# Softmax maxima subtracted as three bfloat16 parts, and a new order of the weight turns and value copies

## The edit

The row maxima are split into three bfloat16 parts, which lie beside one another in the columns of `nmax`. They are read as the upper halves of float32 words; TensorE turns the 128 columns as bfloat16, ScalarE copies them as bfloat16, and the selection matrix `picks` is bfloat16 too and now selects all three parts with one product (its pattern is made from 20 column places instead of 4). VectorE does four small reductions more for each tile. The turn of the first weight matrix moves from even to odd steps (lag 8 to 9), so that a pair's three turns all lie in odd steps: behind the scores, behind the first half of the weighing, and behind the turned scores. The second half of the weighing now comes behind the turn of the hidden rows. On ScalarE the copy of the values comes first in a step. The small tensors of the hidden rows' exponents get a padded shape of 3 by 6.

```diff
 W_ROUND = 7
 W_BACK2 = 8
 W_CLAMP = 8
-W_TURN0 = 8
+W_TURN0 = 9
 W_TURN1 = 9
 W_TURN2 = 9
 HALVES = 3
+PLACES = 20
 SPARE = 6
 CONSTS = 15
 MASKS = 2
...
         minusb = sb("minusb", [P, P], BF16)
         future_s, future_t, masked_t = (
             hT[:, TILES - SPARE - 3 + i, :].rearrange("p (j c) -> p j c", j=HG) for i in range(3))
-        pick = sb("pick", [P, GROUPS], F32)
-        picks = sb("picks", [P, GROUPS, P], F32)
+        places = sb("places", [P, PLACES], F32)
+        pick = sb("pick", [P, 2, GROUPS], F32)
+        picks = sb("picks", [P, GROUPS, P], BF16)
         tops = sb("tops", [P, 2, HG, GROUPS, 2], F32)
         minus_half = sb("minus_half", [P, 2], F32)
 
...
         kT = sb("kT", [P, 2, GROUPS, P], F32)
         pT = sb("pT", [P, HALVES, 2, GROUPS, P], F32)
         nmax = sb("nmax", [P, 2, HG, HD], F32)
-        nT = sb("nT", [P, P], F32)
+        nT = sb("nT", [P, P], BF16)
         rsum = sb("rsum", [P, 2, HO], F32)
         attn = sb("attn", [P, D], F32)
         h = sb("h", [P, 2, D], F32)
-        amax = sb("amax", [P, NB], F32)
-        powr = sb("powr", [P, NB], I32)
-        inv = sb("inv", [P, 2, NB], I32)
-        fac = sb("fac", [P, 4, NB], BF16)
+        amax = sb("amax", [P, 3, 6], F32)
+        powr = sb("powr", [P, 3, 7], I32)
+        inv = sb("inv", [P, 2, 3, 6], I32)
+        fac = sb("fac", [P, 4, 3, 6], BF16)
+        maxima_of = amax.rearrange("p a b -> p (a b)")[:, 0:NB]
+        powers_of = powr[:, :, 0:6]
+        inv_of = inv.rearrange("p u a b -> p u (a b)")[:, :, 0:NB]
+        fac_of = fac.rearrange("p u a b -> p u (a b)")[:, :, 0:NB]
         z8 = sb("z8", [P, 2, D], FP8)
         zb = sb("zb", [P, 2, D], BF16)
         hq = sb("hq", [P, 2, D], BF16)
...
             def turn_maxima(n):
                 pe.wait_ge(nmax_ready, n + 1)
                 pe.wait_ge(k_copied, min(n + 2, TILES))
-                nc.tensor.transpose(turn[:, 0:P], nmax[:, n % 2, :, :].rearrange("p r c -> p (r c)"),
-                                    ident[:, :]).then_inc(n_turned, 1)
+                upper = nmax[:, n % 2, :, :].rearrange("p r c -> p (r c)").bitcast(BF16)
+                nc.tensor.transpose(turn[:, 0:P // 2].bitcast(BF16),
+                                    upper.rearrange("p (c t) -> p c t", t=2)[:, :, 1],
+                                    identb[:, :]).then_inc(n_turned, 1)
 
             def mask_turned(n):
                 for eye, mask in ((minusb, future_t), (hundredb, masked_t)):
...
                                              hq[:, n % 2, k * P:(k + 1) * P], identb[:, :])
                 mm.then_inc(th_ready, 1)
 
-            steps([(SCORE, scores), at(W_TURN1, turn_weights, 1), (TURN_Q, turn_q), at(WEIGH, weigh, 0),
-                   at(W_TURN2, turn_weights, 2), (TURN_K, turn_k), (SCORE, turned_scores),
-                   (SCORE, turn_maxima), (SCORE, mask_turned), (SCORE, subtract_maxima),
-                   at(WEIGH, weigh, 1), at(W_TURN0, turn_weights, 0), (TURN_H, turn_hidden)])
+            steps([(SCORE, scores), at(W_TURN0, turn_weights, 0), (TURN_Q, turn_q), at(WEIGH, weigh, 0),
+                   at(W_TURN1, turn_weights, 1), (TURN_K, turn_k), (SCORE, turned_scores),
+                   at(W_TURN2, turn_weights, 2), (SCORE, turn_maxima), (SCORE, mask_turned),
+                   (SCORE, subtract_maxima), (TURN_H, turn_hidden), at(WEIGH, weigh, 1)])
 
         @block.scalar
         def _(act):
...
                                  ).then_inc(identb_ready, 1)
             nc.scalar.activation(minusb[:, :], ident[:, :], ACT.Copy, scale=-1.0
                                  ).then_inc(identb_ready, 1)
-            act.wait_ge(pick_ready, 1)
-            nc.scalar.activation(picks[:, :, :], pick[:, :].unsqueeze(2).to_broadcast([P, GROUPS, P]),
+            act.wait_ge(pick_ready, 3)
+            nc.scalar.activation(picks[:, :, :], pick[:, 1, :].unsqueeze(2).to_broadcast([P, GROUPS, P]),
                                  ACT.Copy).then_inc(picks_ready, 1)
 
             def scale_mask(n):
...
             def copy_maxima(n):
                 act.wait_ge(n_turned, n + 1)
                 wait(act, st_done, n)
-                nc.scalar.activation(nT[:, :], turn[:, 0:P], ACT.Copy).then_inc(n_copied, 1)
+                nc.scalar.activation(nT[:, :], turn[:, 0:P // 2].bitcast(BF16), ACT.Copy).then_inc(n_copied, 1)
 
             def exponentials(n):
                 act.wait_ge(st_done, n + 1)
...
                 nc.scalar.activation(to, turnw.rearrange("p (k c) -> p k c", k=NK),
                                      ACT.Copy).then_inc(tw_free, 1)
 
-            steps([(HIDDEN, hidden), at(W_TURN1, copy_weights, 1), (TURN_Q, copy_q),
-                   (NORMALISE, normalise), at(W_TURN2, copy_weights, 2), (TURN_K, copy_k),
-                   (WIDEN_H, widen), (COPY_VALS, copy_values), (TURN_K, scale_mask), (SCORE, copy_maxima), (SCORE, exponentials),
-                   at(W_TURN0, copy_weights, 0), (TURN_H, copy_hidden)])
+            steps([(COPY_VALS, copy_values), (HIDDEN, hidden), at(W_TURN0, copy_weights, 0),
+                   (TURN_Q, copy_q), (NORMALISE, normalise), at(W_TURN1, copy_weights, 1),
+                   (TURN_K, copy_k), (TURN_K, scale_mask), (WIDEN_H, widen), (SCORE, copy_maxima),
+                   at(W_TURN2, copy_weights, 2), (SCORE, exponentials), (TURN_H, copy_hidden)])
 
         @block.gpsimd
         def _(pool):
...
 
         @block.vector
         def _(dve):
+            nc.vector.memset(amax[:, :, :], 0.0).then_inc(edge_ready, 1)
             dve.wait_ge(ident_in, 16)
-            nc.vector.tensor_reduce(pick[:, :],
-                                    ident[:, :].rearrange("p (r c) -> p c r", c=HD)[:, 0:GROUPS, :],
+            nc.vector.tensor_reduce(places[:, :],
+                                    ident[:, :].rearrange("p (r c) -> p c r", c=HD)[:, 0:PLACES, :],
                                     AX, ALU.add).then_inc(pick_ready, 1)
+            dve.wait_ge(pick_ready, 1)
+            place = places[:, :].rearrange("p (s g) -> p s g", g=GROUPS)
+            nc.vector.tensor_tensor(pick[:, 0, :], place[:, 4, :], place[:, 1, :], ALU.subtract
+                                    ).then_inc(pick_ready, 1)
+            dve.wait_ge(pick_ready, 2)
+            nc.vector.tensor_tensor(pick[:, 1, :], pick[:, 0, :], place[:, 3, :], ALU.subtract
+                                    ).then_inc(pick_ready, 1)
 
             def statistics(n):
                 dve.wait_ge(x_in[n % AHEAD], (n // AHEAD + 1) * 16)
...
                 wait(dve, n_turned, n - 1)
                 dve.wait_ge(max_ready, n * 2 + 2)
                 nc.vector.tensor_reduce(nmax[:, u, :, 0:GROUPS], tops[:, u, :, :, :], AX, ALU.min
+                                        ).then_inc(split_steps, 1)
+                nc.vector.tensor_reduce(upper_half(u, 1), tops[:, u, :, :, :], AX, ALU.min, negate=True
+                                        ).then_inc(split_steps, 1)
+
+            def upper_half(u, s):
+
+                half = nmax[:, u, :, s * GROUPS:(s + 1) * GROUPS].bitcast(BF16)
+                return half.rearrange("p r (g t) -> p r g t", t=2)[:, :, :, 1]
+
+            def pairs(u, s):
+
+                both = nmax[:, u, :, s * GROUPS:(s + 2) * GROUPS]
+                return both.rearrange("p r (t g) -> p r g t", t=2)
+
+            def split_maxima(n):
+                u = n % 2
+                dve.wait_ge(split_steps, n * 4 + 2)
+                nc.vector.tensor_reduce(nmax[:, u, :, 2 * GROUPS:3 * GROUPS], pairs(u, 0), AX, ALU.add
+                                        ).then_inc(split_steps, 1)
+                dve.wait_ge(split_steps, n * 4 + 3)
+                rest = nmax[:, u, :, 2 * GROUPS:3 * GROUPS].unsqueeze(3)
+                nc.vector.tensor_reduce(upper_half(u, 3), rest, AX, ALU.min, negate=True
+                                        ).then_inc(split_steps, 1)
+                dve.wait_ge(split_steps, n * 4 + 4)
+                nc.vector.tensor_reduce(nmax[:, u, :, 4 * GROUPS:5 * GROUPS], pairs(u, 2), AX, ALU.add
                                         ).then_inc(nmax_ready, 1)
 
             def reciprocals(n):
...
                                         ).then_inc(wq_ready, 1)
 
             steps([(OUT, reciprocals), (OUT, weigh_outputs), 
-                   (SHIFT2, shifts2), (SCORE, maxima), (SCORE, limit_maxima),
+                   (SHIFT2, shifts2), (SCORE, maxima), (SCORE, limit_maxima), (SCORE, split_maxima),
                    (W_MAXIMA, weight_maxima), (W_FACTORS, weight_factors), (W_CLAMP, clamp_weights), (W_CLAMP, scale_weights),
                    (OUT, statistics2), (STATS, statistics), (OUT, mean_and_variance2),
                    (STATS, mean_and_variance), (HIDDEN, hidden_maxima), (SCALE_H, clamp_hidden),
...
```

More of the change, by code:

```diff
@@ L248, in attention_phase @@
         nmax_ready = sem("nmax_ready")
+        split_steps = sem("split_steps")
         st_done = sem("st_done")
@@ L260, in attention_phase @@
```

(15 more changed lines are left out.)

## The computation

```python
x = x + mha(layernorm(x), ctx, ctx)          # 16 heads of 32, causal, masked scores are -10000
h = q_act(layernorm(x))                      # blocks of 32, shared exponent, 3 mantissa bits
gate, up = h @ q_w(w_gate).T, h @ q_w(w_up).T
x = x + q_act(silu(gate) * up) @ q_w(w_down).T
```

## The kernel as it stood

| what | value |
|---|---|
| median of 3 runs | 771.28 us (769.02 to 772.07) |
| the profiled execution | 771.65 us, span 769.9 us |
| TensorE busy | 709.2 us, 92% |
| VectorE busy | 614.4 us, 80% |
| ScalarE busy | 533.4 us, 69% |
| GpSimd busy | 440.9 us, 57% |
| 60 to 180 us: TensorE, VectorE busy, granted clock | 112.83, 99.13 us of 120, 0.91 |
| 180 to 300 us: TensorE, VectorE busy, granted clock | 111.30, 105.03 us of 120, 0.96 |
| 420 to 760 us (FFN): TensorE, VectorE busy, granted clock | 334.90, 282.87 us of 340, 1.00 |

### Profiler output for the unedited kernel

One profiled execution on the slowest core, in us unless ns is written; L12 is line 12 of the kernel. 1 busy time (PEld: TensorE's weight loads), 2 busy tenths in 40 slices (PEclk: granted clock), 3 DMA queues, 4 the chain that ended last, 5 costly groups with the idle time before them and its releaser, 6 DMA issues. The chain is left out here.

```text
span 769.9 us, 22773 instructions
## 1 busy us (share of the span) xinstructions
PE 709.2 (92%) x8759; PEld 488.1 (63%) x8800; DVE 614.4 (80%) x1425; ACT 533.4 (69%) x887; POOL 440.9 (57%) x451
## 2 busy tenths in 40 slices
PE   3999998999999999899749999999999999999996
PEld 3889887888888788788624444444444444444442
DVE  4568988688988889798558888888888888888886
ACT  4446465666767667675577778777778777777775
POOL 4666798677797777778634444444444444444442
PEclk9989998799999999998659999999999999999999
DMA  5332223232223232211000000000000000000001
GB/s 181 98 99 76 77 73 97 73 98 73 72 81 97 72 99 71 68 44 32 2 1 0 29 15 29 29 28 15 28 29 14 29 28 28 15 29 29 15 28 42
DMA packets 20988, 39.28 MB, mean 51 GB/s; under 512 B 2320, under 2 KB 2448, under 8 KB 20880
## 3 DMA queue, kind: packets, MB, share of 16 engines
q1 hardware_dynamic: 20880, 37.82, 15.0%
HBM read 29.43 MB, written 8.39 MB: 49 GB/s over the span
## 5 line engine op out<-in xcount | busy, mean ns | idle before, releaser
L974 POOL TENSOR_TENSOR fz<-inter,finv 128x512 fp8e4<-128x512 f32 x128 | 151.1, 1181 | 215.2 <-DVE finv L1023 215.2
L956 ACT ACTIVATE fzb<-fz 128x512 bf16<-128x512 fp8e4 x128 | 144.0, 1125 | 0.0
L988 DVE TENSOR_TENSOR inter<-sg,u_ps 128x512 f32<-128x512 f32 x128 | 87.9, 687 | 56.5 <-ACT sg L943 50.2
L912 PE MATMUL g_ps<-gateT,hT 128*128 128x512 bf16 x497 | 130.0, 381 | 2.3 <-PEq L165 1.3
L912 PE MATMUL u_ps<-upT,hT 128*128 128x512 bf16 x499 | 130.4, 381 | 0.7
L963 ACT ACTIVATE iT<-t_ps 128x512 bf16<-128x512 bf16 x128 | 76.4, 597 | 78.4 <-PE t_ps L920 78.4
L930 PE MATMUL y_ps<-downT,iT 128*128 128x512 bf16 x499 | 129.6, 379 | 0.7
L429 PE MATMUL o_ps<-vals,pT 128*128 128x33 f32 x1024 | 127.7, 281 | 2.3 <-issue 2.3
L429 PEld LDWEIGHTS o_ps<-vals,pT 128*128 128x128 f32 x1024 | 124.1, 198 | 6.8 <-issue 3.1
L660 POOL TENSOR_TENSOR wy<-wM,wy 128x512 f32<-128x512 bf16 x48 | 54.5, 1162 | 68.0 <-DVE wM L823 68.0
L516 ACT ACTIVATE pT<-s_ps 128x1024 f32<-128x1024 f32 x64 | 62.0, 1021 | 43.7 <-PE s_ps L416 43.7
(11 more groups left out here) (89 smaller groups left out, 1195.5 us busy)
## 6 DMA issues: line engine op xcount, KB each, us to landing
x<-x_dram SPq DMA_DIRECT2D x32, 256.0 KB, 2.7
ctx<-ctx_dram SPq DMA_DIRECT2D x32, 256.0 KB, 2.9
out_dram<-y SPq DMA_DIRECT2D x32, 256.0 KB, 2.0
wraw<-w_gate_dram SPq DMA_DIRECT2D x16, 256.0 KB, 3.4
wraw<-w_up_dram SPq DMA_DIRECT2D x16, 256.0 KB, 3.8
wraw<-w_down_dram SPq DMA_DIRECT2D x16, 256.0 KB, 4.5
ident<-identity_dram SPq DMA_DIRECT2D x1, 64.0 KB, 1.8
```

The source lines that it names most:

```text
L912: mm = nc.tensor.matmul(to[:, s, :], hT[:, tile, k * P:(k + 1) * P], w[:, k, cols], start=(k == 0), stop=(k == NK - 1))
L956: nc.scalar.activation(blocks_last(zb[:, s, :]), z8[:, c % 3, :].rearrange("p (b j) -> p j b", b=NB), ACT.Copy).then_inc(zb_ready, 1)
L974: nc.gpsimd.tensor_tensor(z8[:, c % 3, :].rearrange("p (b j) -> p b j", b=NB), inter[:, s, :].rearrange("p (b j) -> p b j", b=NB), inv[:, ...
L988: nc.vector.tensor_tensor(inter[:, s, :], sg[:, s, :], u_ps[:, s, :], ALU.mult).then_inc(inter_ready, 1)
```

## Expected

VectorE and TensorE were both taken as near their limit in the attention phase, VectorE never idle in even steps. A saving of 0.3 us a pair over 16 pairs, 5 us, gave 766.5 us, range 757 to 780 us.

## Timing with the edit

Slower: a run takes 1.5% more time than it did.

The changed kernel takes 783.95 us, median of 4 runs (780.98 to 787.02), against 771.59 us for the kernel before on the same chip (median of 4 runs): ratio 1.0154, 95% interval 1.011 to 1.0198. The profiled execution took 782.56 us, with a span of 780.8 us.

The account below looks back on a forecast made before the run.

Parts of the forecast that it names:

- the products shrink by 0.77 us a tile: TensorE, attention phase: sixteen subtraction products fall from 1.18 us in float32 to 0.41 us with bfloat16, 0.77 us a tile.
- the vanished waits: TensorE, attention phase: waits for the turned maxima's copy (0.33 us a tile) and gate copy (0.78 us a pair) mostly go.
- VectorE gets 0.8 us a tile more: VectorE, attention phase: four more small reductions of 0.19 us, three dependent, add about 0.8 us a tile, 1.6 a pair.
- a pair saves at most the old VectorE wait less the new work, 2.1 - 1.6 = 0.5 us: Attention phase, pair of tiles: VectorE's 2.1 us wait for TensorE less 1.6 us new work caps the saving; 0.3 taken.
- the even steps pay the new work in full: Even steps, with the weights' clamp and scale: VectorE is never idle, so its 0.8 us a tile is paid in full.
- the new work was to fit into a wait: Odd steps, where most of VectorE's 2.1 us a pair of waiting lies: the reductions' 0.8 us a tile fits in.
- The way to the other side: Odd steps: TensorE, after waiting, gets low clock more often; 0.5 to 1 us a pair lost, 780 us; slower 0.27.

## Review

### Why the prediction was wrong

The forecast was 766.5 us, range 757 to 780; 783.95 us was measured, outside the range and on the other side. The main cause of the outcome: VectorE already set the pace of the even steps, the split gave it 0.75 us more for each tile, and TensorE's waits of before, with the time that it saved, became one wait of about 2.5 us in each odd step, behind which TensorE was granted about half its speed (0.54 to 0.59 in eight odd steps of ten). Either price alone leaves two thirds of the loss: without the four reductions, or with the wait broken up by turns of the queries that nothing needs, the kernel still takes 1.0098 and 1.0102 of the time before, where the change takes 1.0154; with both taken away it takes 0.9896.

- That the products shrink by 0.77 us a tile: right in size. They went from 1.18 to 0.43 us. That this and the vanished waits (0.78 us a pair for the gate copy, 0.33 us a tile for the turned maxima) would shorten TensorE's lists: right, its waits of those two kinds went from 8.3 to 0.5 us in 120 us.
- That VectorE gets 0.8 us a tile more: right, the four reductions push the operation behind them 0.75 us back in the trace.
- That "a pair saves at most the old VectorE wait less the new work, 2.1 - 1.6 = 0.5 us": this is the step that failed. It treated the old wait as time that a shorter TensorE gives back. Over 20 tiles VectorE's waits for TensorE were 2.64 us a pair before and 2.64 us after; all that went were 0.31 us of other waits. VectorE's busy time rose by 0.79 us a pair, more than twice what those gave back. VectorE waits at the end of the odd step, for products that come behind TensorE's own wait; with the clock at half there (0.87 against 0.93 over the stretch; in the step shown the turned scores 2.03 us instead of 1.12) they end no sooner. The pair grew from 22.76 to 23.39 us.
- That the even steps pay the new work in full: not so, they went from 12.36 to 12.17 us. There VectorE's clamp of the weights (128x1536) got shorter, a mean of 0.72 us against 1.16 us, and its waits for GpSimd in front of the clamp, 0.26 us a pair, vanished: the clamp came when GpSimd was done. That was not foreseen, and it was luck: it hid most of the new work there. The odd steps, where the new work was to fit into a wait, grew from 10.40 to 11.22 us.
- The way to the other side was named with its mechanism and 780 us, at a chance of 0.27: TensorE, waiting for VectorE, gets the low clock more often, and the odd step behind pays. The trace shows that in eight pairs of ten, with one difference: the wait stands in the odd step itself, in front of the products that pay for it. The pair lost 0.63 us, within the 0.5 to 1 us named. It was priced as an exception though the kernel before already showed it: at 269 us its clock fell behind waits of 0.39 and 0.78 us that lay 1.17 us apart.

The two prices do not add up. With the wait filled, where the clock is 0.95 with and without them, the four reductions cost 2.1 parts in 100 (0.9896 to 1.0102). With float32 products they cost 2.4 (0.9966 to 1.0202), but there the clock falls from 0.95 to 0.91 as well. In the change, at the low clock, their removal brings 1.0154 to 1.0098 and the filled wait 1.0154 to 1.0102; both pairs of intervals overlap. The steps show why so little comes back. Without the reductions the odd step, held by the slow TensorE, stays at 11.2 us, and the even step falls by 0.26 us only, as VectorE's clamp, beside GpSimd again, takes 0.49 us longer. With the wait filled the odd step falls from 11.22 to 9.43 us, but the even step rises from 12.17 to 13.56 us: 0.67 us for the clamp and 0.66 us for waits in front of it for GpSimd. So GpSimd's weight work is a third party to the pair, which the prediction did not have.

The new order of the lists is not to blame by itself: alone it measured 0.9966 (0.9925 to 1.0007). It does gather TensorE's waits in front of the weighing, 2.0 us a pair on average, at a granted clock of 0.95; the shorter products lengthen them to 2.5 us, at 0.87. The old order does not help the split either: with both the kernel was slower than the change, 1.0282, at a granted clock of 0.84. Which part of the new order helps the split was not tried.

The Trainium skill, page "TensorE: Matmul & The Clock Gate", section "Why this matters for your kernels", asks to avoid idle gaps between bursts of products, since idleness brings the clock back to half. The runs agree on the effect: with products that nothing needs in the middle of the long pause, the granted clock rose from 0.87 to 0.95. On the size the measurement decides: half clock stood here behind pauses of 2.34 to 2.92 us, shorter than the gaps of which that section warns.

### What to carry to other kernels

Time saved on an engine that waits for another in the same steps was worth nothing here, and on TensorE less than nothing, since the saved time turned into a pause and the pause into a lower clock: here the shortened products, with little else changed, cost 1.3 parts in 100 against the same order with the long ones. Before work is moved from TensorE to VectorE, count the waits of VectorE by step and ask what each of them waits for: only a wait that stands on work that is really shortened comes back. If the slack of TensorE cannot be used, break up its longest pause with work, and look at what then sets the pace.

### What the runs showed of the hardware

Sixteen subtraction products of 32 x 128 take 0.43 us on average with bfloat16 operands, odd steps at the low clock included, and 1.18 us with float32 ones. Small reductions of VectorE on 128x16 results show 0.17 to 0.19 us each, but they start 0.11 us apart when independent and 0.21 to 0.22 us apart when each waits for the last, so of the 0.75 us a tile three chained starts are 0.64 us.

VectorE's clamp of a 128x1536 bfloat16 tile took between 0.55 and 1.40 us in the traces of this case, 1391 ns on average with the wait filled (1.39 us each time) and 718 ns in the change (eight times 0.55, twice 1.39 us), each over ten calls:

```profile
L879 DVE TENSOR_SCALAR wM<-wM 128x1536 bf16<-128x1536 bf16 x10 | 13.9, 1391 | 6.9 <-POOL wM L679 6.6
```

```profile
L878 DVE TENSOR_SCALAR wM<-wM 128x1536 bf16<-128x1536 bf16 x10 | 7.2, 718 | 0.2
```

In the filled kernel one such clamp ran from 217.00 to 218.39 us, with GpSimd's rounding of the hidden rows from 216.94 to 217.98 us across its start. In the change one took 0.55 us that began at 247.45 us, when GpSimd had just ended an operation at 247.42; GpSimd's next began at 247.61 us, within the clamp, and did not lengthen it. The Trainium skill, page "SBUF — State Buffer", section "SBUF: two separate sides", says that GpSimd and certain operations of VectorE take a shared pair of ports as an exclusive lock, and that the one that comes second waits. The trace agrees in kind: the clamp was 0.84 us longer where GpSimd's operation had 0.98 us left to run. In the kernel without the four reductions a clamp that began at 245.86 us, with 0.76 us of the same operation left, took 1.18 us, 0.63 us longer. So moving one engine's work in time changes the price of the other's, which is part of why the even step with the wait filled rose to 13.56 us.
